# A spectral convolution over eight images: the first four mixed tiles move among image 0's groups

## The diff under test

The loads of tiles 0 to 3 and their mixes go between image 0's groups; the channel matrix `wrt` joins the first constants, and eight tables come after image 1's second group, with a semaphore of their own. In the opening, groups 0 to 4 of image 1 get earlier slots, and groups 5 to 7 go to slots 59 to 63, beside the first two gamma spreads. These three use banks 0 and 1 for their projection and transposes, one bank each, and the last two gamma transposes (`gt`) move to slots 59 and 60. ScalarE's slot order follows TensorE's.

```diff
-             pad={23: 0, 24: 1, 25: 2, 26: 3}, gt={24: 0, 25: 1, 26: 2, 27: 3},
+             pad={23: 0, 24: 1, 26: 2, 27: 3}, gt={24: 0, 25: 1, 59: 2, 60: 3},
...
-FIRST_RAW = {2: 0, 8: 1, 17: 2, 20: 3, 21: 4, 23: 5, 25: 6, 27: 7}
-FIRST_TURN = {12: 0, 14: 1, 18: 2, 21: 3, 22: 4, 24: 5, 26: 6, 28: 7}
-FIRST_MIX = {0: (0, 0), 1: (0, 1), 7: (1, 0), 10: (1, 1), 18: (2, 0), 19: (2, 1), 22: (3, 0), 24: (3, 1)}
+FIRST_RAW = {1: 0, 3: 1, 8: 2, 11: 3, 17: 4, 59: 5, 61: 6, 62: 7}
+FIRST_TURN = {4: 0, 6: 1, 14: 2, 16: 3, 18: 4, 60: 5, 62: 6, 63: 7}
+FIRST_BETA = {12: 0, 13: 1, 15: 2, 16: 3, 18: 4, 60: 5, 62: 6, 63: 7}
+FRONT_MIX = {1: 0, 2: 1, 4: 2, 6: 3}
+APART = FG + 5
+def first_banks(k):
+    return (4 + k % 2, 2 + k % 2) if k < APART else (0, 1)
...
-        first_consts = [(proj, tab["proj"]), (ident, tab["ident"])]
-        consts = [(waves_m, tab["waves_m"]), (gather, tab["gather"]), (freq, tab["freq"]), (trig, tab["trig"]), (grid, tab["grid"]),
-                  (corner, tab["corner"]), (fold, tab["fold"]),
-                  (spread_m, tab["spread_m"]), (expand, tab["expand"]), (comb, tab["comb"]),
-                  (wrt_sb, wrt), (wrg_sb, wrg), (w1a_sb, w1a), (w1b_sb, w1b), (b1_sb, b1), (w2_sb, w2), (b2_sb, b2)]
+        first_consts = [(proj, tab["proj"]), (ident, tab["ident"]), (wrt_sb, wrt)]
+        consts = [(waves_m, tab["waves_m"]), (freq, tab["freq"]), (wrg_sb, wrg), (w1a_sb, w1a), (w1b_sb, w1b),
+                  (b1_sb, b1), (w2_sb, w2), (b2_sb, b2)]
+        late_consts = [(grid, tab["grid"]), (corner, tab["corner"]), (trig, tab["trig"]), (gather, tab["gather"]),
+                       (fold, tab["fold"]), (spread_m, tab["spread_m"]), (expand, tab["expand"]), (comb, tab["comb"])]
...
             for g in range(FG):
                 load_front(0, g)
+                if g in FRONT_MIX:
+                    load_mix(FRONT_MIX[g])
                 if g == 5:
                     for dst, src in consts:
                         sp.dma_start(dst[:], src).then_inc(const_in, 16)
-            for t in range(XS):
-                load_mix(t)
             for g in range(FG):
                 load_front(1, g)
+                if g == 1:
+                    for dst, src in late_consts:
+                        sp.dma_start(dst[:], src).then_inc(late_in, 16)
                 if g == 4:
-                    load_mix(XS)
                     for t in range(RS // 2):
                         load_res(t)
...
             def first_project(b, g):
...
-                if k >= 2:
+                if k >= APART:
+                    pe.wait_ge(z_sb, 2 * EARLY)
+                    pe.wait_ge(pre_sb, k)
+                elif k >= 2:
                     pe.wait_ge(pre_sb, k - 1)
...
             def first_turn(b, g):
...
-                if k >= 2:
+                if k >= APART:
+                    pe.wait_ge(z_sb, 2 * EARLY)
+                    pe.wait_ge(pre_beta, k)
+                elif k >= 2:
                     pe.wait_ge(pre_beta, k - 1)
...
             def mix(t, pair):
...
+                if t == EARLY:
+                    pe.wait_ge(pre_beta if pair else pre_sb, 2 * FG)
...
             def gamma_spread(u):
...
                 if u == -GLAG:
-                    pe.wait_ge(pre_beta, 2 * FG)
+                    pe.wait_ge(pre_beta, APART)
...
             def slot(p, s):
...
                 if f == 1:
+                    if s in FIRST_TURN:
+                        first_turn(f, FIRST_TURN[s])
                     if s in FIRST_RAW:
                         first_project(f, FIRST_RAW[s])
-                    if s in FIRST_TURN:
-                        first_turn(f, FIRST_TURN[s])
-                    if s in FIRST_MIX:
-                        mix(*FIRST_MIX[s])
...
                 if s in w["bt"]:
...
+                    if (q, i) == (1, 0):
+                        pe.wait_ge(pre_beta, 2 * FG)
...
                 if s == w["tab"]:
...
+                    if q == 0:
+                        pe.wait_ge(late_in, LATE_READY)
...
             for g in range(FG):
                 first_project(0, g)
                 if g >= 1:
                     first_turn(0, g - 1)
+                if g in FRONT_MIX:
+                    mix(FRONT_MIX[g], 0)
+                    mix(FRONT_MIX[g], 1)
...
             def exponents(k):
+                if k == 0:
+                    dve.wait_ge(late_in, LATE_READY)
```

More of the change, by code:

```diff
@@ L310, in build @@
         first_in = sem("first_in")
-        const_in = sem("const_in")
+        const_in, late_in = sem("const_in"), sem("late_in")
         const_set = sem("const_set")
@@ L331, in build @@
         dve_step = sem("dve_step")
-        first_consts = [(proj, tab["proj"]), (ident, tab["ident"])]
-        consts = [(waves_m, tab["waves_m"]), (gather, tab["gather"]), (freq, tab["freq"]), (trig, tab["trig"]), (grid, tab["grid"]),
-                  (corner, tab["corner"]), (fold, tab["fold"]),
-                  (spread_m, tab["spread_m"]), (expand, tab["expand"]), (comb, tab["comb"]),
-                  (wrt_sb, wrt), (wrg_sb, wrg), (w1a_sb, w1a), (w1b_sb, w1b), (b1_sb, b1), (w2_sb, w2), (b2_sb, b2)]
+        first_consts = [(proj, tab["proj"]), (ident, tab["ident"]), (wrt_sb, wrt)]
[3 more added lines that the diff above has]
+                       (fold, tab["fold"]), (spread_m, tab["spread_m"]), (expand, tab["expand"]), (comb, tab["comb"])]
+        LATE_READY = 16 * len(late_consts)
         CONST_READY = 16 * len(consts)
@@ L446, in first_project @@
                 pe.wait_ge(xn_in[front_place(b, g)], 64 * front_loads(b, g))
-                if k >= 2:
+                if k >= APART:
+                    pe.wait_ge(z_sb, 2 * EARLY)
+                    pe.wait_ge(pre_sb, k)
+                elif k >= 2:
                     pe.wait_ge(pre_sb, k - 1)
+                bank = first_banks(k)[0]
                 for a in range(2):
                     for j in range(4):
-                        last = mm(ps[32 * j:32 * j + 32, 4 + k % 2, :], proj[:, a, :],
+                        last = mm(ps[32 * j:32 * j + 32, bank, :], proj[:, a, :],
                                   places[front_place(b, g)][:, :, 2 * j + a, :], start=(a == 0), stop=(a == 1))
@@ L457, in first_turn @@
                 pe.wait_ge(pre_sb, k + 1)
-                if k >= 2:
+                if k >= APART:
+                    pe.wait_ge(z_sb, 2 * EARLY)
+                    pe.wait_ge(pre_beta, k)
+                elif k >= 2:
                     pe.wait_ge(pre_beta, k - 1)
+                bank = first_banks(k)[1]
                 for i in range(4):
-                    last = tr(ps[:, 2 + k % 2, P * i:P * (i + 1)], dsb[:, k % 2, P * i:P * (i + 1)], ident[:])
+                    last = tr(ps[:, bank, P * i:P * (i + 1)], dsb[:, k % 2, P * i:P * (i + 1)], ident[:])
                 last.then_inc(pre_turn, 1)
@@ L698, in first_raw @@
                     act.wait_ge(pre_turn, k - 1)
-                copy(dsb[:, k % 2, :], ps[:, 4 + k % 2, :]).then_inc(pre_sb, 1)
+                copy(dsb[:, k % 2, :], ps[:, first_banks(k)[0], :]).then_inc(pre_sb, 1)
             def first_turned(b, g):
@@ L704, in first_turned @@
                 copy(beta[:, :, 32 * g:32 * (g + 1)],
-                     ps[:, 2 + k % 2, :].rearrange("p (c r) -> p r c", r=16)[:, 0:2 * NR, :]).then_inc(pre_beta, 1)
+                     ps[:, first_banks(k)[1], :].rearrange("p (c r) -> p r c", r=16)[:, 0:2 * NR, :]).then_inc(pre_beta, 1)
             def z_rows(t, pair):
@@ L785, in slot @@
                 if f == 1:
+                    if s in FIRST_BETA:
+                        first_turned(f, FIRST_BETA[s])
                     if s in FIRST_RAW:
                         first_raw(f, FIRST_RAW[s])
[L788 to L791, removed]
                 elif f < NB:
@@ L801, in _ @@
                     first_turned(0, g - 1)
+                if g in FRONT_MIX:
+                    z_rows(FRONT_MIX[g], 0)
+                    z_rows(FRONT_MIX[g], 1)
             first_turned(0, FG - 1)
```

## The computation

```python
xf = fftshift(fft2(x, norm='ortho'))
mag = abs(xf).mean(axis=1)
center = mag[:, h0:h0 + 7, w0:w0 + 7].reshape(B, 49)
params = relu(center @ w1 + b1) @ w2 + b2
kern = aniso_kernels(params)            # 7 x 7, one per image
real_f, imag_f = conv(xf.real, kern), conv(xf.imag, kern)
rr = einsum('bchw,oc->bohw', real_f, wr)
ii = einsum('bchw,oc->bohw', imag_f, wr)
return ifft2(ifftshift(rr + 1j * ii), norm='ortho').real + x
```

## Where the time went without the edit

| | us |
|---|---|
| median of three runs | 1744.1 (1742.94 to 1746.6) |
| profiled execution, its own time | 1743.48 |
| its span in the profile | 1741.7 |
| TensorE matmul busy (PE) | 1677.2 (96%) |
| VectorE busy (DVE) | 1024.4 (59%) |
| ScalarE busy (ACT) | 596.1 (34%) |
| GpSimd busy (POOL) | 758.5 (44%) |

### Its profile

The page is one execution under the profiler, slowest core; times in us unless marked ns, Lnnn a source line. Parts: engine busy times, 40 slices in busy tenths (PEclk is TensorE's granted clock), DMA queues, the critical chain, the costliest instruction groups (busy, mean ns, idle before and its releaser), DMA issues.

```text
span 1741.7 us, 35879 instructions
## 1 busy us (share of the span) xinstructions
PE 1677.2 (96%) x14658; PEld 1215.6 (70%) x14658; DVE 1024.4 (59%) x2205; ACT 596.1 (34%) x1017; POOL 758.5 (44%) x516
## 2 busy tenths in 40 slices
PE   5788999999999999999999999999999999999995
PEld 1446777777777777777777767777777777777774
DVE  0225776457744677447755477646774478755552
ACT  1342333333243333433333333333334333332221
POOL 0003435545443544444454443454544355555555
PEclk8899999999999999999999999999999999999998
DMA  9984899888898988989898889988889777788863
GB/s 372 409 326 171 312 347 358 296 325 314 327 371 293 335 321 333 343 280 349 339 330 322 311 305 351 356 304 310 327 326 364 260 253 263 275 289 301 299 236 133
DMA packets 149580, 541.51 MB, mean 311 GB/s; under 512 B 17394, under 2 KB 17657, under 8 KB 149418
## 3 DMA queue, kind: packets, MB, share of 16 engines
q1 hardware_dynamic: 112554, 404.99, 65.1%
q0 software_dynamic: 36864, 134.23, 19.6%
HBM read 404.94 MB, written 134.22 MB: 310 GB/s over the span
## 4 chain that ended last, share of the span: by engine, by line
PE 92%; SPq 2%; ACT 2%; DMA 2%; issue 1%; DVE 1%; POOL 1%; DVEq 0%; POOLq 0%
PE ps L478 52%; PE ps L507 8%; PE ps L528 8%; PE ps L495 7%; PE ps L440 5%; PE ps L577 3%; PE ps L467 1%; PE ps L633 1%; DMA xn<-in_xn 1%; SPq L362 1%; PE ps L569 1%; PE ps L451 1%; PE ps L642 1%; SPq L388 1%; POOL res L418 1%
## 5 line engine op out<-in xcount | busy, mean ns | idle before, releaser
L418 POOL TENSOR_TENSOR res<-res,zs 128x1024 f32<-128x1024 f32 x256 | 611.5, 2389 | 894.3 <-DVE res L994 599.8
L478 PE MATMUL ps<-wrt_sb,xc 128*128 128x256 f32 x4096 | 975.5, 387 | 0.0
L478 PEld LDWEIGHTS ps<-wrt_sb,xc 128*128 128x128 f32 x4096 | 757.2, 191 | 170.6 <-issue 65.7
L994 DVE TENSOR_TENSOR res<-res,ps 128x512 f32<-128x512 f32 x512 | 317.5, 682 | 390.1 <-PE ps L528 390.1
L680 ACT ACTIVATE zs<-ps 128x512 f32<-128x512 f32 x512 | 305.5, 597 | 688.0 <-PE ps L478 686.5
L981 DVE SCALAR_TENSOR_TENSOR zs<-zs,wt,ps 128x256 f32<-128x256 f32 x1024 | 412.4, 475 | 205.5 <-PE ps L507 204.9
L421 POOL DMA_DIRECT2D out<-res x256 | 146.8, 574 | 80.8 <-POOL res L418 69.2
L528 PEld LDWEIGHTS ps<-comb_sb,turned 32*128 32x128 f32 x4096 | 126.3, 186 | 45.9 <-issue 45.1
L528 PE MATMUL ps<-comb_sb,turned 32*128 32x128 f32 x4096 | 150.8, 283 | 3.4 <-DVE res L994 2.8
L507 PE MATMUL ps<-dsb,expand_sb 8*128 8x256 f32 x2048 | 147.0, 401 | 3.5 <-issue 2.0
L680 ACT ACTIVATE dsb<-ps 128x512 f32<-128x512 f32 x144 | 86.0, 597 | 159.5 <-PE ps L495 103.6
(11 more groups left out here) (123 smaller groups left out, 662.7 us busy)
## 6 DMA issues: line engine op xcount, KB each, us to landing
xc<-in_xc SPq DMA_DIRECT2D x256, 512.0 KB, 5.2
res<-in_xm SPq DMA_DIRECT2D x256, 512.0 KB, 6.7
out<-res POOLq DMA_DIRECT2D x256, 512.0 KB, 6.9
xn<-in_xn SPq DMA_DIRECT2D x224, 512.0 KB, 8.3
res<-in_xn SPq DMA_DIRECT2D x32, 512.0 KB, 14.2
fold_sb<-in_fold SPq DMA_DIRECT2D x1, 448.0 KB
spread_m_sb<-in_spread_m SPq DMA_DIRECT2D x1, 448.0 KB
comb_sb<-in_comb SPq DMA_DIRECT2D x1, 256.0 KB
```

Source lines behind the costliest of these rows:

```text
L418: nc.gpsimd.tensor_tensor(v, v, zs[:, t % ZS, :, :], ALU.add).then_inc(r_add, 1)
L478: last = mm(ps[:, pair, C * i:C * (i + 1)], xc[:, t % XS, h, P * n:P * (n + 1)], wrt_sb[:, h, :], start=(h == 0), stop=(h == CH - 1))
L994: tt(rows, rows, ps[:, 2 + i, :].rearrange("p (n o) -> p n o", o=OG), ALU.add).then_inc(gam_add, 1)
```

## On the chip

About level: a run takes 0.35% less time than it did.

The changed kernel takes 1737.53 us (median of six runs, 1734.82 to 1741.79) beside 1744.26 us for the kernel before: a ratio of 0.9965, with a 95% interval of 0.9953 to 0.9978, or 6.7 us less. The run that left the trace took 1741.79 us, the slowest of the six, so the trace shows less than the median does.

A forecast was written before the change was run, and what follows sets the result against it. TensorE was taken as the bound after the opening, so the shift reaches the end whole: first gamma spread 16 us earlier, some 7 us given back, 9.5 us saved, giving 1734.5 us, between 1728 and 1740.

The forecast's parts named there:

- the 9.5 us expected: Opening: image 1's first transposes start at about 126 us instead of 135.42, and this saving reaches the kernel's end whole.
- the eight half-tile mixes leave the chain: Image 0's chain: mixes of 1.9 us each move to TensorE's wait for loads, 15 us, not all counting.
- what refills the first gaps: Image 0's chain: groups 0 to 4 of image 1, now early, fill the first gaps; no separate size given.
- what is given back: Between the two gamma spreads: groups 5 to 7, three projections of 1.9 us with copies and transposes, add some 7 us.
- the 16 us by which its first gamma spread was to come earlier: Behind VectorE's gamma terms: the first gamma spread comes at about 113.5 us instead of 129.81.
- the way to the other side: TensorE idles under VectorE's terms, its clock falls, groups 5 to 7 run slow or late: 10 us, about 1745; slower 0.05.
- end at about 110.5 again: Opening: VectorE's gamma terms, which ran from 98.79 to 110.42 us, were expected to end at about the same time.
- Only two padding copies and two turns stand before the first gamma spread: Behind VectorE's terms: only these, the copies 1.0 us each, precede the spread, so it comes at about 113.5 us.
- Two parts balance at the start: Ahead of image 0: 2.1 MB of tiles and 1.5 MB of constants sent back nearly balance, estimated 1 us later.

## Review

### Why the time came out within the forecast and the reason given for it did not hold

The main cause of the measured outcome is the new places of image 1's groups: groups 0 to 4 in the early gaps of the chain, groups 5 to 7 between the first two gamma spreads. With that alone the kernel took 1736.41 us beside 1743.98 us, a ratio of 0.9956 (0.9936 to 0.9976); the whole change has 0.9965 (0.9953 to 0.9978).

- **The size.** 1734.5 us was forecast, with 1728 to 1740 as the range; 1737.53 us was measured. Of the 9.5 us expected 6.7 came. In the traced run, the slowest of six, image 1's first transposes moved by 3.9 us only (135.42 to 131.51, where about 126 was forecast), and 3.9 us less would be 1740.4, just past the edge of the range. With the reason below not holding, the good number is in part luck.
- **The step that failed: "the eight half-tile mixes leave the chain", the forecast's reason for the gain,** worth up to 15 us of which not all was to count. With all of the change kept, but the mixes put back into the chain and tile 3's load moved back with them, the kernel took 1736.32 us (0.9950, 0.9937 to 0.9962). With the groups in their old slots the mixes and the tables moved together gave 0.9975, the tables alone 0.9977. Taking the mixes out was worth nothing that these times show. In the traces the way from image 0's last projected group to image 1's first transposes took 77.3 us without them and 79.5 us with them, from a start 1.7 us earlier with one tile less to load ahead; behind VectorE's gamma terms, where two mixes are 3.8 us of work, the difference was 1.2 us. The mixes had filled gaps: with them in the chain the clock was 0.97 up to the end of these terms and 0.92 behind, without them 0.88 and 0.76. Up to the end of the terms the changed kernel took 56.87 us, the kernel before 56.77, though some 8 us of TensorE's work, counted at the full clock, had gone from there.
- **What the sum held instead.** The forecast named image 1's groups only as what refills the first gaps and what is given back later. Yet of the 16 us by which its first gamma spread was to come earlier the two mixes behind the terms are 3.8 us, while the four projections and five sets of transposes that no longer stand there are some 11 us.
- **Why the groups' places help.** In the kernel before, four projections stood between the end of the terms and the first gamma spread, and TensorE then waited 2.8 us for VectorE's additions before the second. With the groups alone moved, one projection less stands behind the terms, the other three fill that wait, and the stretch from the end of the terms to image 1's first transposes fell from 25.00 to 21.55 us. In the traces of all five kernels with the groups moved it takes 20.4 to 21.6 us, in the three others 23.2 to 25.0.
- **The clock, named only as the way to the other side.** From 100 to 120 us TensorE was busy for 12.22 us instead of 19.25, and the granted clock was 0.67, a mean of full speed (2.4 GHz) and half of it (1.2 GHz), where it had been 1.00. Before that it had fallen to half from 83.4 to 90.3 us and from 97.1 to 100.5. With matmuls that nothing reads put into the idle places the clock stayed at 1.00 up to image 1's first transposes, and the kernel took 1733.55 us, 4.0 us less, with intervals that just touch. The trace shows where: the two earlier falls had cost 2.9 and 1.4 us; behind the terms the way to image 1's first transposes took 20.36 us instead of 20.41, as the added matmuls also held up the chain there, so no price of the third fall is shown. More work made it faster; this was the price of the idle time. The Trainium skill, page "TensorE: Matmul & The Clock Gate", section "HAM oscillation — how this bites in real kernels", says that waits for loads between bursts of matmuls send the array's clock back to its lower level. The trace agrees in kind, with other waits: ahead of the last fall, which began at 107.3 us, and within it TensorE waited 1.8, 2.9 and 2.1 us for VectorE and ScalarE.
- **The forecast that VectorE's gamma terms "end at about 110.5 again".** Right: they ended at 111.1, and image 0's last group was projected 0.6 us later, where 1 us was estimated.
- **"Only two padding copies and two turns stand before the first gamma spread", at about 113.5 us: the term of the sum that missed most.** The spread came at 117.52. The sum had left out the last kernel table on the way, which the trace before shows: eight matmuls (2.08 us at half the clock, 1.16 us before) and ScalarE's copy of it (1.09 us) before the first padding copy. The turns, which transpose the padded terms, took 1.1 us instead of 0.66.
- **What is given back: from the first gamma spread to image 1's first transposes 12.5 us forecast, 14.0 measured.** Nearly right: the three groups went one after the other through their bank pair, without a wait for a load.
- **Two parts balance at the start.** Loading the four tiles ahead costs start time, and sending the tables back pays for it: with the tables left where they were, image 0's last group was projected at 60.12 us instead of 54.23, and the changed kernel took 1744.05 us, as much as before. The tables moved alone gave 1741.76 us, 2.2 us less by the medians. The forecast's balance of the two was right.

What stays open: from image 1's first transposes to the loop's first mix the kernels took 15.1 to 15.6 us with the clock at 0.97 to 1.00, and 17.4 to 18.0 us where it was 0.81 to 0.84. The kernels with the groups moved show both, and no run here tells what decides it. The parts do not add up either: the mixes and the tables gave 4.1 us without the groups' places and nothing on top of them, and why is not shown. The trace of the kernel with the tables left where they were does not show the loss of its median. Nor do single traces account for all of the medians' difference: they are one run each, and runs of one kernel differ by 4 to 11 us, together with their mean clock.

### What to carry to other kernels

Work taken out of a chain is worth what the engine does with the gap. Where TensorE fills gaps of a chain that is bound by waits, look first at whether the stretch goes by its busy time or by the waits (here for VectorE's terms), and look at the granted clock where the change opens idle time: here it took back 4.3 us. When a change has three parts, run them apart: here one brought the time of the whole, and the other two together gave 4.1 us without it and nothing on top of it.

### What the runs showed of the hardware that was not expected

Adding 13.5 us of unread matmuls to TensorE, the engine that bounds the kernel, made it 4.0 us faster by the medians, with a mean granted clock of 0.990 instead of 0.981 in the traced runs. Without them the clock fell although no single wait of TensorE between 54 and 131 us was longer than 2.9 us. It also fell for a while late in the loop with TensorE as busy as before (0.91 from 1495 to 1515 us of the kernel after, 18.45 of 20 us busy; 1.00 three microseconds further on before, 18.46 us busy). Falls like this one are there without the change too: in windows of 20 us the loop of the kernel before shows four, the kernel after five and the one with the unread matmuls two. The one more goes with the 1.7 us that the loop of the kernel after gave back, and the two against five are a part of the difference between 0.990 and 0.981.
